# A query stage's residual additions wait tile by tile, and the router's second choice, ranks, slots and weights move from steps 2 to 4 to steps 6 to 9

## The chip, the core and the metric

The kernel runs on one core of a Trainium2 chip. The metric is the device time of one execution in microseconds (us). The core has five engines with queues of their own: TensorE (PE, matrix multiplies and transposes), VectorE (DVE), ScalarE (ACT), GpSimd (POOL) and SyncE (SP, which issues DMAs here). Engines meet only at semaphores: an instruction raises one when it is done, and another engine's queue stands still until the value that it waits for is reached.

## The reference

An audio tower of three layers: a token layer with routed experts, a linear attention with residual, and a feed-forward layer with 8 routed experts of which each token uses 2. The changed part is the query side of the attention, its residual addition, the layer norm behind it and the routing of the next layer. Cut to that:

```python
q = hidden_states @ Wq.T + bq                     # 16 heads of 128
sq = elu_plus_one(q)
qkv = jnp.einsum('bhsd,bhde->bhse', sq, kv)       # kv and k_sum come from the stage before
norm = jnp.einsum('bhsd,bhd->bhs', sq, k_sum)
attn = qkv / (norm[..., None] + EPS)
h = h + attn.transpose(0, 2, 1, 3).reshape(b, s, H * D) @ Wo.T
...
x = _layernorm(h)
probs = jax.nn.softmax(x @ gate_w.T)              # 8 experts
weights, indices = jax.lax.top_k(probs, 2)        # first choice, second choice
weights = weights / weights.sum(-1, keepdims=True)
```

## The kernel before

The program is a chain of stages with a barrier of all engines behind each: routing and experts of the token layer, keys and values, **the query stage** (`attend_phase`, tiles named `q_...`, about 700 to 1469 us of the span), then the shared expert, the routed experts and the rest of the shared expert.

The query stage works on 8 sequences (`B`) of 375 tokens, each in 3 tiles of 125 tokens (`BT`, `TP`), and 16 heads (`NH`): 128 heads in all. Its loop has a counter `n` and all engines run through the same counter. In step `n` TensorE computes the queries of head `n` (12 matmuls at L78 to L80 into `q_qp`), the output projection of head `n-3` (9 matmuls at L78 to L80 into `q_wp`, tile 0 first, tiles 1 and 2 later), the transposes of head `n-2` (L1727, out of `q_at`) and the attention of head `n-1` (L1720, L1721 into `q_op`). Every product is three matmuls, since operands are split into a high and a low part. VectorE computes in a step: `weigh` of head `n-2` (L1907 to L1910: sum `q_o`, reciprocal, scaled result `q_at`), the low part of the query features (L1899), the features of head `n` (L1894), and the low part of the turned attention (`q_a_lo`, L1915). TensorE's transposes wait for `q_at`. The queues run in the order of the loop body: what VectorE does at the end of step `n` lies ahead of `weigh` in step `n+1`.

Work that comes once for a sequence is placed by a table of numbers. `ended(n, j)` gives the sequence `s` for which `n` is 16(s+1)+j. A number `j` of 16 or more means a step of the sequence after next, so this text counts steps modulo 16: number 18 is step 2, 22 is step 6, and the loop is at that moment in the heads of a sequence `s+2`, while steps below 16 handle `s+1`.

```python
ADD, STATS, VAR, ROOT, NORM, TURN, CHOOSE, RANK, SLOT = 2, 3, 5, 6, 7, 9, 17, 19, 20
STEPS = NHEADS + SLOT + 1
```

For VectorE that means, step by step: residual additions `finish` in step 2 (L1923, three additions of 125x512 out of `q_wp`), statistics in steps 3, 4 and 5 (L1928), variance in 5, ScalarE's root in 6, `normalise` of tile 0 in 7 (L91 to L93, L1943) and of tiles 1 and 2 in 8, transposes and logits on TensorE in 9 to 16, softmax in steps 0 and 1 (L1965 to L1968), the first choice in step 1, **the second choice in step 2** (`choose(s, 1)`: L1975 to L1979, L1984, three times L1987; ten small operations), TensorE's `ranks` in step 3 (L1769, L1770), `weights` in step 3 (L1995 to L1998, four operations), `find_slots` in step 4 (L2003 to L2009, six operations). The first sequence has its routing in the steps of the third, so the second sequence (steps 16 to 31) has additions but no second choice.

Behind head 127 the loop goes on with these pieces alone. GpSimd scatters the token numbers to the slots of a sequence once `find_slots` has raised `slots_done` (L1691, six indirect DMAs at L1694). TensorE raises `wo_full` when a head's projection is done for all three tiles. `finish` waits for 16 of these for a sequence, and the first head of the next sequence waits for all three additions before it overwrites `q_wp`.

## Time and profile before

| | |
|---|---|
| median of 3 runs | 2241.68 us (2236.01 to 2250.61) |
| the profiled execution | 2251.12 us |
| its span | 2249.5 us |
| TensorE matmuls busy | 1960.0 us, 87% |
| VectorE busy | 1334.5 us, 59% |
| ScalarE busy | 1008.5 us, 45% |
| GpSimd busy | 390.9 us, 17% |
| mean granted TensorE clock | 0.93 of full speed |

Times in the trace are microseconds from the span's start. A timeline row has its start, its length, the engine, the line, the operation with the tile written and the tiles read, the count where several were merged, and in brackets the idle time of the engine before it with what ended it. PEclk is the share of full TensorE clock that was granted in a stretch.

### The profile page before, as it was taken

The page shows a single profiled execution, that of the slowest core. Times are in us where ns is not written, and L with a number is a line of the kernel's source. Part 1 is how long each engine was busy: PE and PEld are TensorE (multiplying, and loading weights), DVE is VectorE, ACT ScalarE, POOL GpSimd, SP SyncE. Part 2 cuts the span into 40 slices and gives each one's busy share as a digit, 9 for nine tenths or more (in the row PEclk, how much of TensorE's full clock was granted, in tenths as well). Part 3 has the DMA queues.
Part 4 walks back from the last instruction along what each step waited for, and adds up shares of the span by engine and source line. Part 5 has one row for each costly group of instructions (what it writes and reads, how often), then busy time and mean ns, then how long its engine had stood idle before and what let it go on. Part 6 is the DMA issues. An engine that isn't in the chain of part 4 may idle for free. (4 is left out here: it accounts for less than half of the span.)

```text
span 2249.5 us, 34399 instructions
## 1 busy us (share of the span) xinstructions
PE 1960.0 (87%) x11594; PEld 1748.8 (78%) x11594; DVE 1334.5 (59%) x2976; ACT 1008.5 (45%) x1987; POOL 390.9 (17%) x459
## 2 busy tenths in 40 slices
PE   4763999369995999999999999667899999979998
PEld 3652899247785888889888898556799999978998
DVE  5654455488854766666766767533566666634433
ACT  4752666134543544444444444221566666643111
POOL 0244322322200000110101101110211122112420
PEclk9876899679997999999999999878899999989999
DMA  6752665646624422121221211262677777739651
GB/s 187 183 125 61 191 188 167 169 129 200 190 88 145 131 72 85 36 72 56 72 86 35 72 56 42 69 160 67 221 238 240 241 242 234 233 140 252 189 151 37
DMA packets 150033, 312.25 MB, mean 139 GB/s; under 512 B 39457, under 2 KB 48193, under 8 KB 149899
## 3 DMA queue, kind: packets, MB, share of 16 engines
q1 hardware_dynamic: 103506, 218.51, 30.2%
q0 software_dynamic: 35040, 59.24, 10.7%
q10 hardware_dynamic: 11352, 32.76, 5.0%
q8 instruction: 78, 1.28, 0.3%
q14 instruction: 57, 0.46, 0.1%
HBM read 210.63 MB, written 99.62 MB: 138 GB/s over the span
## 5 line engine op out<-in xcount | busy, mean ns | idle before, releaser
L78 PE MATMUL ex_gu<-ex_x_hi,ex_w_hi 128*128 128x256 f32 x744 | 211.4, 284 | 3.8 <-issue 3.8
L80 PE MATMUL ex_gu<-ex_x_hi,ex_w_lo 128*128 128x256 f32 x744 | 211.4, 284 | 0.0
L79 PE MATMUL ex_gu<-ex_x_lo,ex_w_hi 128*128 128x256 f32 x744 | 210.7, 283 | 0.0
L78 PE MATMUL q_qp<-q_x_hi,q_wq_hi 128*128 128x376 f32 x512 | 179.5, 351 | 21.2 <-DMA q_kv<-kv_lo 18.3
L79 PE MATMUL q_qp<-q_x_lo,q_wq_hi 128*128 128x376 f32 x512 | 173.1, 338 | 0.0
L80 PE MATMUL q_qp<-q_x_hi,q_wq_lo 128*128 128x376 f32 x512 | 172.5, 337 | 0.0
L78 PE MATMUL q_wp<-q_wo_hi,q_a_hi 128*125 128x512 f32 x384 | 164.1, 427 | 0.0
L1818 ACT ACTIVATE q_o<-q_op 125x390 f32<-125x390 f32 x128 | 63.6, 497 | 223.6 <-PE q_op L1721 223.6
L79 PE MATMUL q_wp<-q_wo_lo,q_a_hi 128*125 128x512 f32 x384 | 154.8, 403 | 0.0
L1907 DVE TENSOR_TENSOR q_o<-q_op,q_o 125x390 f32<-125x390 f32 x128 | 72.3, 565 | 137.4 <-ACT q_o L1818 137.0
L80 PE MATMUL q_wp<-q_wo_hi,q_a_lo 128*125 128x512 f32 x384 | 153.2, 399 | 0.0
L1809 ACT ACTIVATE q_ex<-q_qp,q_minus 128x376 f32<-128x376 f32 x128 | 73.6, 575 | 164.7 <-PE q_qp L80 164.7
L78 PEld LDWEIGHTS ex_gu<-ex_x_hi,ex_w_hi 128*128 128x128 f32 x744 | 136.0, 183 | 5.8 <-issue 4.4
L79 PEld LDWEIGHTS ex_gu<-ex_x_lo,ex_w_hi 128*128 128x128 f32 x744 | 136.1, 183 | 1.2
L80 PEld LDWEIGHTS ex_gu<-ex_x_hi,ex_w_lo 128*128 128x128 f32 x744 | 136.2, 183 | 0.0
L1894 DVE SCALAR_TENSOR_TENSOR q_sq<-q_qp,q_more,q_ex 128x376 f32<-128x376 f32 x128 | 77.9, 609 | 84.1 <-ACT q_ex L1812 83.3
L2599 DVE TENSOR_TENSOR ex_w_lo<-ex_w_raw,ex_w_hi 128x704 fp32r<-128x704 f32 x124 | 110.1, 890 | 25.7 <-ACT ex_w_hi L2596 25.0
L1691 POOL TENSOR_TENSOR q_small<-q_small 1x1 f32<-1x1 f32 x7 | 1.3, 183 | 701.7 <-DVE rt_slots L2009 701.7
L78 PEld LDWEIGHTS q_qp<-q_x_hi,q_wq_hi 128*128 128x128 f32 x512 | 97.8, 191 | 21.8 <-issue 18.4
L2596 ACT ACTIVATE ex_w_hi<-ex_w_raw 128x704 fp32r<-128x704 f32 x124 | 96.6, 781 | 19.7 <-DMA ex_w_raw<-ffn_w 19.7
L1720 PE MATMUL q_op<-q_kv,q_q_hi 128*125 128x260 f32 x384 | 102.2, 333 | 1.4 <-DVE q_a_lo L1915 1.2
L2612 DVE TENSOR_TENSOR ex_w_lo<-ex_w_raw,ex_w_hi 128x512 fp32r<-128x512 f32 (+1 forms) x93 | 58.6, 686 | 73.7 <-ACT ex_w_hi L2609 73.7
(417 smaller groups left out, 5853.0 us busy)
## 6 DMA issues: line engine op xcount, KB each, us to landing
ex_w_raw<-ffn_w SPq DMA_DIRECT2D x31, 1408.0 KB
ex_w_raw<-ffn_w SPq DMA_DIRECT2D x31, 512.0 KB
y<-ex_y ACTq DMA_DIRECT2D x31, 512.0 KB
tok_y<-te_y SPq DMA_DIRECT2D x27, 512.0 KB
tr_raw<-tok_w ACTq DMA_DIRECT2D x18, 448.0 KB, 6.6
xT_hi<-kv_x_hi SPq DMA_DIRECT2D x8, 752.0 KB
xT_lo<-kv_x_lo SPq DMA_DIRECT2D x8, 752.0 KB
q_x_hi<-xT_hi SPq DMA_DIRECT2D x8, 752.0 KB
```

The costliest lines, as they stand in the source:

```text
L78: eng.matmul(out, w_hi, x_hi, start=first, stop=False)
L79: eng.matmul(out, w_hi, x_lo, start=False, stop=False)
L80: return eng.matmul(out, w_lo, x_hi, start=False, stop=last)
L1691: nc.gpsimd.tensor_tensor(small[:, 0:1], small[:, 1:2], small[:, 1:2], ALU.add).then_inc(summed, 1)
L1720: pe.matmul(att[:, i, :], q_hi[:, z, tk], kv[:, b % 2, :, g, :], start=True, stop=False)
L1809: a.activation(ex[:, z, :], qp[:, 0:BN], ACT.Relu, bias=minus[:, h:h + 1], scale=-1.0).then_inc(neg_done, 1)
L1818: a.activation(o[:], att[:, :, VW:2 * VW], ACT.Copy).then_inc(low_done, 1)
L1894: v.scalar_tensor_tensor(out=sq[:], in0=qp[:, 0:BN], scalar=more[:, h:h + 1], in1=ex[:, z, :], op0=ALU.add, op1=ALU.max).then_inc(sq_done, 1)
L1907: link(v.tensor_tensor(o[:], att[:, :, 0:VW], o[:], ALU.add))
L2596: nc.scalar.activation(hi, raw, ACT.Copy).then_inc(w1hi_done, 1)
L2599: nc.vector.tensor_tensor(lo, raw, hi.bitcast(F32), ALU.subtract).then_inc(w1lo_done, 1)
L2612: nc.vector.tensor_tensor(lo, raw, hi.bitcast(F32), ALU.subtract).then_inc(w2lo_done, 1)
```

## The change

Two things, in the query stage alone. First, the projection of a sequence's last head raises a semaphore for each tile (`seq_full[i]`) in place of one `wo_full`, and each of the three residual additions waits for its own tile. In the other direction TensorE's first head of the next sequence waits, tile by tile, for the addition of that tile. Second, the table is written anew: the first choice stays in step 1, the second choice goes from step 2 to 6, TensorE's ranks from 3 to 7, the slots from 4 to 8, and the weights from 3 to 9, now behind the slots. The loop has five steps more at its end, in which only such pieces are left. What each piece computes is the same.

```diff
--- before.py
+++ after.py
@@ -1471,8 +1471,9 @@
     EARLY = 1
     NHEADS = B * NH
 
-    ADD, STATS, VAR, ROOT, NORM, TURN, CHOOSE, RANK, SLOT = 2, 3, 5, 6, 7, 9, 17, 19, 20
-    STEPS = NHEADS + SLOT + 1
+    ADD, STATS, VAR, ROOT, NORM, TURN = 2, 3, 5, 6, 7, 9
+    SOFT, FIRST, SECOND, RANK, SLOT, WEIGH = 16, 17, 22, 23, 24, 25
+    STEPS = NHEADS + WEIGH + 1
     with Semaphores(nc) as sems, ExitStack() as ctx:
         def sb(name, shape, dt=F32):
             return ctx.enter_context(nc.sbuf_tensor(f"q_{name}", shape, dt))
@@ -1566,6 +1567,7 @@
         ahi_done = sem("ahi_done")
         alo_done = sem("alo_done")
         wo_full = sem("wo_full")
+        seq_full = [sem(f"seq_full{t}") for t in range(BT)]
         res_done = sem("res_done")
         stats = sem("stats")
         var_done = sem("var_done")
@@ -1606,6 +1608,14 @@
                     wq_lo[:, c].rearrange("p k n -> p (k n)")
             return wo[:, at], raw[:, i % RING, :], wo_hi[:, 2 * c:2 * c + 2, :].rearrange("p h n -> p (h n)"), \
                 wo_lo[:, 2 * c:2 * c + 2, :].rearrange("p h n -> p (h n)")
+
+        def wait_projected(eng, n):
+
+            b, h = n // NH, n % NH
+            if h == NH - 1:
+                eng.wait_ge(seq_full[BT - 1], b + 1)
+            else:
+                eng.wait_ge(wo_full, b * (NH - 1) + h + 1)
 
         block = ctx.enter_context(nc.Block())
 
@@ -1732,13 +1742,15 @@
                 pe.wait_ge(alo_done, n + 1)
                 if b == 0 and h % 2 == 0:
                     pe.wait_ge(wlo_done, PIECES.index(("o", h // 2)) + 1)
-                if h == 0 and b:
-                    pe.wait_ge(res_done, b * BT)
                 for i in tiles:
+                    if h == 0 and b:
+                        pe.wait_ge(res_done, (b - 1) * BT + i + 1)
                     tk = slice(i * TP, (i + 1) * TP)
                     mm = three(pe, wp[0:TP, i, :], a_hi[:, z, tk], a_lo[:, z, tk], wo_hi[:, h, :], wo_lo[:, h, :],
                                h == 0, h == NH - 1)
-                if BT - 1 in tiles:
+                    if h == NH - 1:
+                        mm.then_inc(seq_full[i], 1)
+                if h < NH - 1 and BT - 1 in tiles:
                     mm.then_inc(wo_full, 1)
 
             def transposes(s, k):
@@ -1826,7 +1838,7 @@
             def split_a(n):
                 act.wait_ge(at_full, n + 1)
                 if n >= 2:
-                    act.wait_ge(wo_full, n - 1)
+                    wait_projected(act, n - 2)
                 a.activation(a_hi[:, n % 2, 0:BT * TP].rearrange("p (t q) -> p t q", q=TP), at_T,
                              ACT.Copy).then_inc(ahi_done, 1)
 
@@ -1871,8 +1883,8 @@
                         split_f(ended(n, TURN + 2 * k), k)
                 if ended(n, ROOT) is not None:
                     root(ended(n, ROOT))
-                if ended(n, CHOOSE) is not None:
-                    softmax(ended(n, CHOOSE))
+                if ended(n, SOFT + 1) is not None:
+                    softmax(ended(n, SOFT + 1))
                 if START + n < len(PIECES):
                     split(START + n)
 
@@ -1918,8 +1930,8 @@
 
             def finish(s):
                 dve.wait_ge(res_in[s % 2], 32 * (s // 2 + 1))
-                dve.wait_ge(wo_full, (s + 1) * NH)
                 for i in range(BT):
+                    dve.wait_ge(seq_full[i], s + 1)
                     v.tensor_tensor(res[:, s % 2, i, :], wp[0:TP, i, :], res[:, s % 2, i, :],
                                     ALU.add).then_inc(res_done, 1)
 
@@ -2040,16 +2052,16 @@
                     normalise(ended(n, NORM), (0,))
                 if ended(n, NORM + 1) is not None:
                     normalise(ended(n, NORM + 1), (1, 2))
-                if ended(n, CHOOSE - 1) is not None:
-                    softmax(ended(n, CHOOSE - 1))
-                if ended(n, CHOOSE) is not None:
-                    choose(ended(n, CHOOSE), 0)
-                if ended(n, CHOOSE + 1) is not None:
-                    choose(ended(n, CHOOSE + 1), 1)
-                if ended(n, CHOOSE + 2) is not None:
-                    weights(ended(n, CHOOSE + 2))
+                if ended(n, SOFT) is not None:
+                    softmax(ended(n, SOFT))
+                if ended(n, FIRST) is not None:
+                    choose(ended(n, FIRST), 0)
+                if ended(n, SECOND) is not None:
+                    choose(ended(n, SECOND), 1)
                 if ended(n, SLOT) is not None:
                     find_slots(ended(n, SLOT))
+                if ended(n, WEIGH) is not None:
+                    weights(ended(n, WEIGH))
                 if START + n < len(PIECES):
                     split(START + n)
             dve.wait_ge(count_full, 1)
```

On VectorE, at steps 2 and 3 of the third sequence; `q_room` is the residual, `q_top`, `q_key`, `q_hots`, `q_both` and `q_cum` belong to the choice. Before:

```order
L1915 TENSOR_TENSOR q_a_lo<-q_op,q_a_hi 128x375
L1923 TENSOR_TENSOR q_room<-q_wp,q_room 125x512 x3
L1975 TENSOR_REDUCE q_top<-q_pr 125x3
L1976 TENSOR_TENSOR q_key<-q_pr,q_top 125x24
L1977 SCALAR_TENSOR_TENSOR q_key<-q_key,q_iota 125x24
L1978 TENSOR_REDUCE q_red<-q_key 125x3
L1979 TENSOR_TENSOR q_hots<-q_iota,q_red 125x24
L1984 TENSOR_TENSOR q_both<-q_hots 125x24
L1987 TENSOR_TENSOR q_cum<-q_cum,q_both 125x8 x3
L1907 TENSOR_TENSOR q_o<-q_op,q_o 125x390
L1908 TENSOR_SCALAR q_rn<-q_o 125x3
L1909 RECIPROCAL q_rn<-q_rn 125x3
```

After, at the same place:

```order
L1927 TENSOR_TENSOR q_a_lo<-q_op,q_a_hi 128x375
L1935 TENSOR_TENSOR q_room<-q_wp,q_room 125x512 x3
L1919 TENSOR_TENSOR q_o<-q_op,q_o 125x390
L1920 TENSOR_SCALAR q_rn<-q_o 125x3
L1921 RECIPROCAL q_rn<-q_rn 125x3
```

The ten small operations between the additions and `q_o` have gone. They now stand at the end of step 6 of the same sequence, behind `q_a_lo`:

```order
L1927 TENSOR_TENSOR q_a_lo<-q_op,q_a_hi 128x375
L1987 TENSOR_REDUCE q_top<-q_pr 125x3
L1988 TENSOR_TENSOR q_key<-q_pr,q_top 125x24
L1989 SCALAR_TENSOR_TENSOR q_key<-q_key,q_iota 125x24
L1990 TENSOR_REDUCE q_red<-q_key 125x3
L1991 TENSOR_TENSOR q_hots<-q_iota,q_red 125x24
L1996 TENSOR_TENSOR q_both<-q_hots 125x24
L1999 TENSOR_TENSOR q_cum<-q_cum,q_both 125x8 x3
L1919 TENSOR_TENSOR q_o<-q_op,q_o 125x390
L1920 TENSOR_SCALAR q_rn<-q_o 125x3
```

The slots follow in step 8, behind the normalisation of tiles 1 and 2 of the sequence ahead:

```order
L1927 TENSOR_TENSOR q_a_lo<-q_op,q_a_hi 128x375
L1955 TENSOR_SCALAR q_room<-q_room,q_mv,q_rs 125x512 x2
L2015 TENSOR_TENSOR q_pos<-q_fp,q_region 125x24
L2019 TENSOR_TENSOR q_prod<-q_hots,q_pos 125x24
L2020 TENSOR_REDUCE rt_slot_f<-q_prod 125x3
L2019 TENSOR_TENSOR q_prod<-q_hots,q_pos 125x24
L2020 TENSOR_REDUCE rt_slot_f<-q_prod 125x3
L2021 CAST rt_slots<-rt_slot_f 125x2x3
L1919 TENSOR_TENSOR q_o<-q_op,q_o 125x390
```

Between `q_a_lo` and `q_o` step 8 now holds eight operations where it had the two of `q_room`.

On TensorE, in step 3 of the third sequence, between the projection of tile 0, the turn of `q_at` and the projection of tiles 1 and 2. Before:

```order
L80 MATMUL q_wp<-q_wo_hi,q_a_lo 125x512
L1727 MATMUL q_op<-q_ident,q_at 128x125 x3
L1769 MATMUL q_fp<-q_both,q_upper 125x24
L1770 MATMUL q_fp<-q_cum,q_ones 125x24
L78 MATMUL q_wp<-q_wo_hi,q_a_hi 125x512
```

After, in step 3:

```order
L80 MATMUL q_wp<-q_wo_hi,q_a_lo 125x512
L1737 MATMUL q_op<-q_ident,q_at 128x125 x3
L78 MATMUL q_wp<-q_wo_hi,q_a_hi 125x512
L79 MATMUL q_wp<-q_wo_lo,q_a_hi 125x512
```

After, in step 7:

```order
L80 MATMUL q_wp<-q_wo_hi,q_a_lo 125x512
L1737 MATMUL q_op<-q_ident,q_at 128x125 x3
L1781 MATMUL q_fp<-q_both,q_upper 125x24
L1782 MATMUL q_fp<-q_cum,q_ones 125x24
L78 MATMUL q_wp<-q_wo_hi,q_a_hi 125x512
```

The two rank products have moved by four steps and keep their place within a step, behind the transposes.

## Rows read from the trace of the kernel before

**Rows 1.** The page's first part: busy time, share of the span, count

```profile
PE 1960.0 (87%) x11594; PEld 1748.8 (78%) x11594; DVE 1334.5 (59%) x2976; ACT 1008.5 (45%) x1987; POOL 390.9 (17%) x459
```

**Rows 2.** Windows of six steps: start:end, length, busy time per engine, PEclk, DMA

```profile
803.14:808.54 5.40, 5.40 (x31) 4.55 (x30) 3.92 (x9) 2.40 (x5) 0.00 (x0) 1.00 0.98 329
891.79:899.27 7.48, 5.84 (x35) 5.07 (x34) 5.81 (x20) 2.48 (x5) 0.00 (x0) 1.00 1.00 345
982.61:991.63 9.02, 7.40 (x35) 6.32 (x34) 6.16 (x21) 2.48 (x5) 0.00 (x0) 0.81 0.89 307
1259.36:1268.40 9.04, 7.40 (x35) 6.32 (x34) 6.18 (x21) 2.47 (x5) 0.00 (x0) 0.81 0.88 308
926.28:931.83 5.55, 5.55 (x34) 5.04 (x33) 3.46 (x10) 2.76 (x7) 0.00 (x0) 1.00 0.38 134
931.83:937.66 5.83, 5.83 (x37) 5.37 (x36) 3.11 (x9) 2.37 (x5) 0.00 (x0) 1.00 0.01 3
```

**Rows 3.** Waits of TensorE from 720 to 1430 us: total, times, longest

```profile
PE q_op L1727 <- DVE q_at L1910: 11.3, 7, 1.6
```

**Rows 4.** Timeline: steps 2 and 3 of the fourth sequence, VectorE and TensorE

```profile
978.88 0.54 DVE L1915 TENSOR_TENSOR q_a_lo<-q_op,q_a_hi 128x375 fp32r<-128x375 f32 x1
...
979.67 1.89 DVE L1923 TENSOR_TENSOR q_room<-q_wp,q_room 125x512 f32<-125x512 f32 x3 [0.25 <-PE q_wp L80]
...
981.47 0.17 DVE L1975 TENSOR_REDUCE q_top<-q_pr 125x3 f32<-125x24 f32 x1
...
983.27 0.56 DVE L1907 TENSOR_TENSOR q_o<-q_op,q_o 125x390 f32<-125x390 f32 x1
...
984.89 0.54 PE L1727 MATMUL q_op<-q_ident,q_at 125*128 125x125 f32 x3 [1.62 <-DVE q_at L1910]
...
985.27 0.30 PE L1769 MATMUL q_fp<-q_both,q_upper 125*125 125x24 f32 x2
...
985.63 0.57 PE L78 MATMUL q_wp<-q_wo_hi,q_a_hi 128*125 128x512 f32 x1
```

**Rows 5.** Timeline: VectorE in a step with no extra work

```profile
785.45 0.57 DVE L1907 TENSOR_TENSOR q_o<-q_op,q_o 125x390 f32<-125x390 f32 x1 [1.69 <-ACT q_o L1818]
```

**Rows 6.** Timeline: steps 2 and 3 of the second sequence, no second choice

```profile
799.41 0.54 DVE L1915 TENSOR_TENSOR q_a_lo<-q_op,q_a_hi 128x375 fp32r<-128x375 f32 x1
...
802.00 0.55 DVE L1907 TENSOR_TENSOR q_o<-q_op,q_o 125x390 f32<-125x390 f32 x1
...
803.64 0.51 PE L1727 MATMUL q_op<-q_ident,q_at 125*128 125x125 f32 x3
```

**Rows 7.** Timeline: VectorE in step 8 of the third sequence

```profile
923.02 0.99 DVE L1943 TENSOR_SCALAR q_room<-q_room,q_mv,q_rs 125x512 f32<-125x512 f32 x2
...
924.80 0.56 DVE L1907 TENSOR_TENSOR q_o<-q_op,q_o 125x390 f32<-125x390 f32 x1 [0.78 <-ACT q_o L1818]
```

**Rows 8.** Timeline: VectorE, the slots in step 4, fourth sequence

```profile
994.37 0.16 DVE L2003 TENSOR_TENSOR q_pos<-q_fp,q_region 125x24 f32<-125x24 f32 x1
...
995.63 0.57 DVE L1907 TENSOR_TENSOR q_o<-q_op,q_o 125x390 f32<-125x390 f32 x1
```

**Rows 9.** Timeline: behind the last head, VectorE and TensorE

```profile
1433.74 0.40 PE L80 MATMUL q_wp<-q_wo_hi,q_a_lo 128*125 128x512 f32 x1
...
1435.68 1.89 DVE L1923 TENSOR_TENSOR q_room<-q_wp,q_room 125x512 f32<-125x512 f32 x3 [1.39 <-PE q_wp L80]
...
1443.90 0.21 DVE L1935 TENSOR_SCALAR q_ve<-q_mv 125x3 f32<-125x3 f32 x1
...
1444.61 0.16 DVE L91 SCALAR_TENSOR_TENSOR q_tmp<-q_rs 125x3 f32<-125x3 f32 x1 [0.51 <-ACT q_rs L1837]
...
1446.90 0.86 PE L1754 MATMUL q_fp<-q_ident,q_room 125*128 125x125 f32 x3 [6.86 <-DVE q_room L1943]
```

**Rows 10.** Timeline: VectorE at the end of the stage

```profile
1466.18 0.16 DVE L1995 TENSOR_TENSOR q_red<-q_top 125x3 f32<-125x3 f32 x1
...
1467.34 0.18 DVE L2003 TENSOR_TENSOR q_pos<-q_fp,q_region 125x24 f32<-125x24 f32 x1 [0.39 <-PE q_fp L1770]
```

## The prediction

> **What bounds the kernel now.** TensorE, in the stage that is changed and over the span: its matmuls are busy 87% of it [rows 1]. I read the loop of the query stage step by step, from one start of ScalarE's L1809 to the next. A step takes 5.40 us, and in it TensorE is busy for all of it [rows 2]. So only steps that are longer can be shortened. Step 3 is one of them, in the third to the eighth sequence: 7.48 us in two of these six (third and eighth), 9.02 to 9.04 us in the other four [rows 2]. Above 5.40 that is 2 x 2.08 + 4 x 3.63 = 18.7 us in all.
>
> What is in it: the waits of TensorE show one sort, L1727 for `q_at` from VectorE, 11.3 us in 7 times with 1.6 at most; one of the seven is behind the last head, the other six are step 3 with 1.62 to 1.64 us each, 9.7 us [rows 3, 4]. In four of the six the granted clock over the step is 0.81 and not 1.00 [rows 2]: a stretch at 1.2 GHz follows the wait, and costs 9.02 - 7.48 = 1.54 us each, 6.2 us. The other 2.8 us (0.46 a step) are the rank products, which take 0.36 us between 985.27 and 985.63 [rows 4], and pipe gaps about the wait.
>
> Why TensorE waits: VectorE ends `q_a_lo` of step 2 at 979.42, waits 0.25 us for the projection, does three additions in 1.80 us and the ten operations of the second choice in another 1.80 us, and starts `q_o` at 983.27, 3.85 us after `q_a_lo` [rows 4]. In a step with nothing extra that gap is 1.69 us, all of it idle [rows 5]. With the additions alone, in the second sequence, it is 802.00 - 799.95 = 2.05 us, and that step 3 takes 5.40 us: no loss [rows 6, 2]. In both the turn starts 1.62 to 1.64 us behind `q_o` [rows 4, 6]. **The slack** follows: in the fourth sequence the turn is at 984.89, 2.28 us behind the step's mark 982.61 in place of 0.50 (803.64 - 803.14), so 1.78 to 1.79 late with a gap of 3.85. A gap of 3.85 - 1.79 = 2.06 us is still free. The second sequence stands on that edge.
>
> **The change part by part.**
>
> *Second choice to step 6.* Step 2 loses 1.80 us: gap 2.05, under 2.06, the wait in step 3 goes. In step 6 VectorE has nothing behind `q_a_lo` today, so the gap becomes 1.80 us at most, free as well. Gain: 1.63 us six times, and the four slow-clock stretches with it, since in the stretches of this loop without a wait the clock stays at 1.00. That is 9.8 + 6.2 = 16.0 us.
>
> *Ranks to step 7.* The products stay 0.36 us of TensorE. What they cost when nothing waits is bounded by two steps that carry extra products in the same place: transposes 5.55 (three matmuls more than 31) and logits 5.83 (six more), 0.15 and 0.43 us above 5.40 [rows 2]. I take 0.20 (four short passes, nearer to the transposes). Gain: 0.46 - 0.20 = 0.26, six times, 1.5 us; the ends are 0.0 and 1.9. Their operand is ready long before, since in VectorE's queue the choice lies ahead of the `q_at` that TensorE awaits anyway.
>
> *Slots to step 8.* Here two normalisations stand already: they leave 0.78 of 1.69 us idle, so they take 0.91 [rows 7]. The slots take 995.63 - 994.37 = 1.26 us [rows 8]. Gap 2.17 us, 0.11 over the slack: six times, 0.7 us lost, in step 9. The next transposes also wait for the slots' first operation, which again lies ahead of that `q_at`. Step 4 is relieved, without effect. Bounds: 0 (the operations overlap a little at their start) and 0.3 each, 1.8 us.
>
> *Weights to step 9*, behind one low part (L1948, 0.54 us): 0.77 us more [rows 10] leave the gap below 1.69. Nothing. GpSimd's six scatters start four steps later and nobody in the stage waits for them. SyncE's queue issues what it did, and its stores of the sum wait for the last addition, which comes no later.
>
> *Waits tile by tile.* In the loop tile 0's projection is done early in the step, tile 2's at the 0.25 us wait [rows 4]. With its own semaphores the first addition starts directly behind `q_a_lo` and the third finds its tile ready: the gap of step 2 falls from 2.05 to about 1.75. That is inside the slack already, so 0 us. If each wait broke the overlap of the additions (1.80 us for three that take 1.89), 0.2 us would come back and the gap would be 2.0, still 0. The three waits of TensorE in place of one are all fulfilled by then: 0 to 0.05 us seven times.
>
> *Behind the last head* a chain of single pieces runs, VectorE nearly without idle time. The projection of tile 0 ends at 1434.14 but its addition starts at 1435.68 together with the others [rows 9]; with own waits only the third addition is left behind 1435.68, which saves two of three, 1.20 us. From the additions' end (1437.48) to the variance (1443.90) stand also the second choice, the weights and the slots of the seventh sequence, 1.80 + 0.77 + 1.26 = 3.83 us [rows 4, 8, 9, 10], which all leave. The choice comes back behind the variance. There VectorE waits 0.51 us for ScalarE's root [rows 9], so 1.80 - 0.51 = 1.29 us stay in the chain. The slots come back before the turn at 1446.90 with their first operation only, 0.2 us; the rest, and the weights, lie beside the products and ScalarE's copies. Sum: -1.20 - 3.83 + 1.29 + 0.2 = -3.5 us. At the very end the weights of the last sequence cover TensorE's ranks today: 0.77 us of work, then 0.39 us idle before the slots [rows 10]. Behind the slots they have no cover: +0.77 us, since VectorE's end lets the barrier go. Together -2.8 us.
>
> **Sum.** -16.0 - 1.5 + 0.7 - 2.8 = -19.6 us. From the profiled 2251.12 that is 2231.5. The profiled execution lies 9.4 us above the median of the three runs, for reasons outside this sum, so I take the same difference off the median: 2241.7 - 19.6 = **2222 us**, -0.9%.
>
> **The rivals.**
>
> *The clock is given back more often* (0.28). The same wait of 1.6 us was followed by 1.2 GHz four times of six here. If the executions behind the median had it six times, the gain is 2 x 1.54 = 3.1 us larger: -22.7, 2219 us. The Trainium skill ("TensorE: Matmul & The Clock Gate", section "What's actually happening") says that the chip's look at TensorE's activity is not tied to the program's start, so that the same kernel differs from run to run; by that four of six is one draw, and a gain of 13.4 to 22.7 us is in reach of this trace alone. Four of six against two of six in this trace agrees with it.
>
> *Less clock to give back* (0.08). If it was none of six in those executions: -19.6 + 6.2 = -13.4, 2228 us.
>
> *The wait moves to step 9* (0.09). The slots' 0.11 us is thin; if the gap is 2.4 and the clock falls behind each wait, six times 0.3 + 1.54 come back against 0.7 counted: +10.3 us, 2232 us. Against it: the fall of the clock followed waits of 1.6 us here, and none is seen behind the shorter ones.
>
> *Slower* (0.03). One mechanism: the slack of 2.06 us was read in step 3, where TensorE has no other early work. If steps 7 and 9 had so little slack that both the choice (gap 1.80) and the slots (2.17) make TensorE wait like step 3 today, it pays twice: 12 x 3.63 = 43.6 in place of 18.7, less 2.8 behind the heads: +22 us, 2264. It decides from a slack below about 0.2 us in both steps. Against it: step 9's turn is on its mark with normalisation and transposes.
>
> *The change does not do what it says* (0.02). If the choice is not what makes `q_at` late but the loads that run in the same step (DMA share 0.89 and more [rows 2]), the wait stays: about -3, 2239 us. The second sequence has such a load too, share 0.98, and 5.40 us [rows 2].
>
> **How the numbers follow.** The forecast has 0.50, with its own range of 2216 to 2228: the bounds of the small terms (some 2 us) and the scatter of a median of runs that lie 14.6 us apart. The rivals have 0.28, 0.08, 0.09, 0.03 and 0.02. About 1% is what a measurement of this kernel can tell from no change, 22.4 us. Faster by more than that: half of the first rival (0.14), whose gain lies just at that bound, and of the forecast what scatter of the two medians carries over it, some 0.4 of it (0.20); with a little of the others 0.35. Within 1%: 0.61. Slower: 0.04. The range from 2212 to 2234 takes in the first four cases and leaves the last two and the scatter's ends.
>
> **What would show it.** Right: step 3 of the third to eighth sequence at 5.40 us and clock 1.00; no wait for `q_at` of over 0.3 us in the loop; step 7 at 5.5 to 5.8 us; step 8 or 9 longer by about 0.1 us; from head 127's projection to the first turn of the last sequence's normalised tiles some 3.5 us less; the stage from 700 to 1469 us shorter by 16 to 23 us. Wrong: waits for `q_at` in steps 7 or 9, a clock below 1.00 there, or the stage shorter by this much and a later stage longer by as much, since it starts at another moment.

## The result and the profile after

The changed kernel takes 2224.8 us in the median of 8 runs (2217.94 to 2231.58) against 2242.98 us of the kernel before (8 runs, 2236.01 to 2251.18). The ratio is 0.9916, with a 95% interval of 0.9898 to 0.9933: 18 us or 0.84% faster. The profiled execution took 2231.44 us with a span of 2229.8 us, 19.7 us less span than before.

The page's busy time of TensorE answers to [rows 1]:

```profile
PE 1953.0 (88%) x11594; PEld 1744.0 (78%) x11594; DVE 1331.8 (60%) x2976; ACT 1008.9 (45%) x1987; POOL 391.6 (18%) x459
```

TensorE is busy 7.0 us less, though it does the same matmuls. Most of that is the slow clock: a step 3 at 0.81 has 7.40 us of busy time and one at 1.00 has 5.84 [rows 2], four times 1.56 us, 6.2 in all. The windows answer to [rows 2]. They are step 3 of the second, third and fourth sequence, then steps 7 and 9 of the third; columns as there:

```profile
802.60:808.01 5.41, 5.41 (x31) 4.64 (x30) 3.59 (x9) 2.38 (x5) 0.00 (x0) 1.00 0.98 340
891.26:896.67 5.41, 5.41 (x31) 4.63 (x30) 3.61 (x9) 2.38 (x5) 0.00 (x0) 1.00 1.00 340
980.29:985.69 5.40, 5.40 (x31) 4.63 (x30) 3.60 (x9) 2.38 (x5) 0.00 (x0) 1.00 0.99 324
912.88:918.50 5.62, 5.62 (x35) 5.16 (x34) 3.95 (x13) 2.37 (x5) 0.00 (x0) 1.00 0.00 0
923.89:929.52 5.63, 5.63 (x34) 4.96 (x33) 4.50 (x14) 2.86 (x6) 4.72 (x4) 1.00 0.46 133
```

Step 3 is a plain step in every sequence now, with 31 matmuls, no idle time and clock 1.00. Step 7 holds the four passes of the rank products (35 matmuls) and takes 5.62 us. Step 9 takes 5.63 us where it took 5.55 [rows 2]. The view of the waits, from 720 to 1400 us, has no row of TensorE's matmuls any more. Before, the same window has 9.8 us in six waits; the 11.3 us in seven of [rows 3] run to 1430 us and take in one behind the last head. The timeline of VectorE and TensorE at steps 2 and 3 of the fourth sequence, as [rows 4]:

```profile
976.59 0.54 DVE L1927 TENSOR_TENSOR q_a_lo<-q_op,q_a_hi 128x375 fp32r<-128x375 f32 x1
...
977.04 1.88 DVE L1935 TENSOR_TENSOR q_room<-q_wp,q_room 125x512 f32<-125x512 f32 x3
...
978.84 0.55 DVE L1919 TENSOR_TENSOR q_o<-q_op,q_o 125x390 f32<-125x390 f32 x1
...
980.79 0.49 PE L1737 MATMUL q_op<-q_ident,q_at 125*128 125x125 f32 x3
```

The reader is to see that the first addition starts before `q_a_lo` has ended, and that `q_o` follows the three additions without a pause: they just fill the gap. Gap from the end of `q_a_lo` to the start of `q_o`: 1.71 us, where it was 3.85. Step 8 of the third sequence, as [rows 7, 8]:

```profile
920.64 0.99 DVE L1955 TENSOR_SCALAR q_room<-q_room,q_mv,q_rs 125x512 f32<-125x512 f32 x2
...
921.55 0.17 DVE L2015 TENSOR_TENSOR q_pos<-q_fp,q_region 125x24 f32<-125x24 f32 x1
...
922.83 0.56 DVE L1919 TENSOR_TENSOR q_o<-q_op,q_o 125x390 f32<-125x390 f32 x1
...
924.45 0.31 PEld L1737 LDWEIGHTS q_op<-q_ident,q_at 125*128 125x128 f32 x3 [0.33 <-DVE q_at L1922]
```

Two normalisations and the slots, a gap of 2.10 us (922.83 less 920.73, the end of `q_a_lo`), and the weights for the next turn are loaded late, after 0.33 us of waiting for `q_at`.

Adding up the stretches of both profiled executions, by the start of ScalarE's first operation of a head (L1809 before, L1821 after) and the first DMA of the next stage, in us:

| stretch | before | after | difference |
|---|---|---|---|
| span's start to head 0 | 699.97 | 697.43 | -2.54 |
| head 0 to head 16 | 86.97 | 88.95 | +1.98 |
| head 16 to head 127 | 633.32 | 616.73 | -16.59 |
| head 127 to the first turn of normalised tiles | 26.64 | 22.52 | -4.12 |
| that turn to the next stage | 22.95 | 24.81 | +1.86 |
| next stage to the span's end | 779.6 | 779.3 | -0.3 |

In the first two rows the change moves nothing that has begun. Their lengths differ as much between kernels that are equal there: in the six variants of the changed kernel below that are the same up to head 16 the first is 690.83 to 697.82 us and the second 86.03 to 89.09, and a second profile of the kernel before has 695.43 and 86.86. So the rows that the change does act on give -16.59 - 4.12 + 1.86 = -18.85 us. The whole stage, from head 0 to the next stage, is 753.0 us and was 769.9, 16.9 less.

### The profile page after: what moved, and what is told of

It is laid out like the page before. It is cut to its first block and busy times, and to the rows that moved or that the text cites. A ratio compares the mean times of both kernels' runs of the same rounds, so it can differ in the third digit from the quotient of the medians.

```text
span 2229.8 us, 34399 instructions
## 1 busy us (share of the span) xinstructions
PE 1953.0 (88%) x11594; PEld 1744.0 (78%) x11594; DVE 1331.8 (60%) x2976; ACT 1008.9 (45%) x1987; POOL 391.6 (18%) x459
## 3 DMA queue, kind: packets, MB, share of 16 engines
q8 instruction: 78, 1.28, 0.3%
## 5 line engine op out<-in xcount | busy, mean ns | idle before, releaser
L80 PE MATMUL ex_gu<-ex_x_hi,ex_w_lo 128*128 128x256 f32 x744 | 210.8, 283 | 0.0
L80 PE MATMUL q_qp<-q_x_hi,q_wq_lo 128*128 128x376 f32 x512 | 173.5, 339 | 0.0
L80 PE MATMUL q_wp<-q_wo_hi,q_a_lo 128*125 128x512 f32 x384 | 151.3, 394 | 0.0
L1821 ACT ACTIVATE q_ex<-q_qp,q_minus 128x376 f32<-128x376 f32 x128 | 73.8, 576 | 167.2 <-PE q_qp L80 167.2
L80 PEld LDWEIGHTS ex_gu<-ex_x_hi,ex_w_lo 128*128 128x128 f32 x744 | 135.5, 182 | 0.0
```

What stands on the lines that cost most here:

```text
L80: return eng.matmul(out, w_lo, x_hi, start=False, stop=last)
L1821: a.activation(ex[:, z, :], qp[:, 0:BN], ACT.Relu, bias=minus[:, h:h + 1], scale=-1.0).then_inc(neg_done, 1)
```

## The experiments

Steps, waits and gaps below were read as in the prediction: the gap is from the end of `q_a_lo` to `q_o`, the turn's place is from ScalarE's mark of the step (L1809, or its like) to the first transpose.

**Each half alone.** The first kernel keeps the tile-wise waits and takes the old table:

```diff
-    SOFT, FIRST, SECOND, RANK, SLOT, WEIGH = 16, 17, 22, 23, 24, 25
-    STEPS = NHEADS + WEIGH + 1
+    SOFT, FIRST, SECOND, RANK, SLOT, WEIGH = 16, 17, 18, 19, 20, 19
+    STEPS = NHEADS + SLOT + 1
```

> The residual additions wait tile by tile, the table of steps is that of before. My theory (slack of 2.06 us between q_a_lo and q_o, TensorE waits for what goes beyond it): the gap in step 3 falls from 3.85 to about 3.50 us, so each of the six waits falls from 1.63 to about 1.28 us, 2 us in the loop, and the chain behind the last head loses 1.2 us: 3 us less than before in all if the slow clock follows four of the waits again, up to 9 us less if it follows none. Rival (the tile-wise waits do the work, the moved steps are hidden anyway): some 18 us less than before, no wait in step 3.

Measured: 2239.74 us against 2251.48 us of the kernel before on that chip, ratio 0.9956 (0.9941 to 0.997). Window of step 3 of the fourth sequence:

```profile
978.47:985.60 7.13, 5.85 (x35) 5.08 (x34) 5.88 (x19) 2.48 (x6) 0.00 (x0) 1.00 0.99 344
```

TensorE's waits for `q_at` are 1.28 to 1.30 us long, the gap is 3.51 us, the turn 1.44 us later than in a plain step, the step 7.12 to 7.14 us in all six, and the clock stays at 1.00 in all six. From head 16 to head 127 it takes 625.07 us, 8.3 less than the kernel before: six times 0.34 and four falls of the clock of some 1.55. So the tile-wise waits are not idle where VectorE is late: they take 0.34 us off each wait, as 2.05 - 1.71 says, and in this profile the slow clock went with them. What follows from that about the clock comes below. The rival's 18 us are excluded. The median lies 11.7 us under the kernel before, 6.7 to 13.3 by the interval. That is more than the 3 us that were expected with four falls and in reach of the 9 us without any, which suggests few falls in the unprofiled executions too.

The second keeps the new table and puts the old waits back:

```diff
-                    if h == NH - 1:
-                        mm.then_inc(seq_full[i], 1)
-                if h < NH - 1 and BT - 1 in tiles:
+                if BT - 1 in tiles:
                     mm.then_inc(wo_full, 1)
...
+                dve.wait_ge(wo_full, (s + 1) * NH)
                 for i in range(BT):
-                    dve.wait_ge(seq_full[i], s + 1)
```

> The new table of steps with the old waits of the residual additions. My theory: gap of step 3 back at 2.05 us, on the edge of the slack, no wait there, step 3 at 5.40 us; the loop from head 16 to head 127 as in the changed kernel (16.6 us less than before), behind the last head 1.2 us more than the changed kernel: 17 us less than before. Rival (the tile-wise waits do the work): 2 us less than before or none.

Measured: 2234.3 us, ratio 0.9925 (0.9898 to 0.9952).

```profile
980.02:985.42 5.40, 5.40 (x31) 4.55 (x30) 3.95 (x9) 2.43 (x6) 0.00 (x0) 1.00 0.98 321
```

Gap 2.05 to 2.07 us in step 3 of all seven sequences, the turn in its place, steps of 5.40 to 5.42 us. Heads 16 to 127 take 616.61 us, as with both halves (616.73). The first turn comes 1.32 us later than in the changed kernel (23.84 against 22.52 us behind head 127). In the loop the table does all of it and the tile-wise waits nothing. Behind the last head these save their 1.2 to 1.3 us.

**Is it VectorE's time in that place, and how much is free?** The changed kernel with extra small operations behind the additions, each waiting for the one before like those of the choice; `extra` is a tile that nobody reads, and the list is by sequence:

```diff
                 if ended(n, ADD) is not None:
                     finish(ended(n, ADD))
+                    ib = iota[:].unsqueeze(1).broadcast_to((TP, BT, E))
+                    for _ in range([1, 2, 3, 4, 6, 8, 10, 0][ended(n, ADD)]):
+                        link(v.tensor_tensor(extra[:], ib, ib, ALU.add))
```

> The changed kernel with 1, 2, 3, 4, 6, 8, 10 and 0 extra small operations of VectorE (125x24, 0.215 us each from start to start, into a tile that nobody reads) behind the residual additions of step 2, for the sequences in this order; the last three fall behind or near the end of the heads. It measures the slack and the price of a wait. My theory: gap = 1.71 + 0.215 k - up to 0.1; no wait in step 3 for k = 1, at most 0.1 us for 2, then 0.3, 0.5, 0.9, 1.4 and 1.8 us, each microsecond over 2.06 lengthening the step by one; the clock falls behind the long ones alone (k = 8 and 10), with 1.5 us each. Rival (the loads that run in the same step made the wait, or the choice's results and not its time): step 3 stays at 5.41 us for all k.

Measured (one execution, 2232.03 us), windows of step 3 with 1, 2, 3, 6 and 10 extra operations:

```profile
795.99:801.39 5.40, 5.40 (x31) 4.63 (x30) 3.81 (x9) 2.37 (x6) 0.00 (x0) 1.00 1.00 325
884.69:890.10 5.41, 5.41 (x31) 4.55 (x30) 4.05 (x9) 2.48 (x5) 0.00 (x0) 1.00 1.00 334
973.77:979.39 5.62, 5.50 (x31) 4.57 (x30) 4.27 (x11) 2.48 (x6) 0.00 (x0) 1.00 0.98 321
1152.47:1158.72 6.25, 5.48 (x31) 4.55 (x30) 4.83 (x12) 2.47 (x6) 0.00 (x0) 1.00 0.98 339
1332.63:1339.79 7.16, 5.50 (x31) 4.56 (x30) 5.60 (x16) 2.48 (x5) 0.00 (x0) 1.00 0.28 87
```

| extra operations | 1 | 2 | 3 | 4 | 6 | 8 | 10 |
|---|---|---|---|---|---|---|---|
| gap | 1.91 | 2.13 | 2.35 | 2.56 | 3.00 | 3.43 | 3.87 |
| turn's place | 0.50 | 0.59 | 0.78 | 1.01 | 1.43 | 1.88 | 2.33 |
| step | 5.40 | 5.41 | 5.62 | 5.83 | 6.25 | 6.71 | 7.16 |

Up to a gap of 2.05 (2.07 with the table alone) the turn keeps its place; beyond, it moves by what the gap has more. The step itself grows only from about 2.14 on: ahead of the attention products TensorE has another pause of 0.14 us, which takes up the first tenth. Between the starts of the last projection product and the first attention product lie 0.38 us with one extra operation and 0.24 with two. Each further 0.215 us costs 0.21 us. The clock fell behind none of the waits, not even the ones with 8 and 10 operations, where I had expected it. Step 3 did not stay at 5.41, so the rival that puts the wait on the loads beside it is out: their share of the DMA engines is the same in all rows but the last.

The same with ten operations in the second to the seventh sequence, so that the six gaps are those of the kernel before (`[0, 10, 10, 10, 10, 10, 10, 0]`):

> The changed kernel with ten extra small operations of VectorE behind the residual additions of step 2, in the second to the seventh sequence, so that step 3 of the third to the eighth has the gap it had before, 3.87 us, with results that nobody uses. My theory (it is VectorE's time in that place alone that TensorE waits for): each of the six steps 3 goes from 5.41 to about 7.16 us, 10.5 us more than the changed kernel, ratio to before about 0.9965 if the clock stays high, 0.999 if it falls behind four of the waits. Rival (the choice's own dependencies, as the ranks behind them, made the wait): as the changed kernel, ratio 0.992.

Measured: 2234.83 us against 2243.46, ratio 0.9959 (0.9942 to 0.9976). Waits of TensorE from 720 to 1400 us, and step 3 of the fourth sequence:

```profile
PE q_op L1738 <- DVE q_at L1923: 9.9, 6, 1.6
```

```profile
974.38:981.51 7.13, 5.49 (x31) 4.56 (x30) 5.58 (x15) 2.48 (x5) 0.00 (x0) 1.00 0.98 344
```

Gap 3.87 and steps of 7.13 to 7.15 us in all six; heads 16 to 127 take 627.18 us, 10.45 more than in the changed kernel, of 10.5 expected. Operations without any meaning bring the wait back, and with it 0.43 of the 0.84%. The other half, the slow clock and the ranks behind the wait, did not come back.

**Behind which waits does the clock fall?** First the kernel before once more, on another chip:

> The kernel before, profiled a second time, on another chip: how often the clock falls behind the six waits of step 3. If the fall hangs on chance, another number than four of six; if it hangs on the kernel's own rhythm, again four or all that lie at the same distance from each other. The waits themselves 1.6 us each, six times, in both cases.

Step 3 of the third, fourth and eighth sequence:

```profile
887.15:894.62 7.47, 5.83 (x35) 5.07 (x34) 5.81 (x20) 2.48 (x5) 0.00 (x0) 1.00 0.99 346
977.89:986.94 9.05, 7.39 (x35) 6.36 (x34) 6.34 (x21) 2.47 (x5) 0.00 (x0) 0.81 0.89 308
1347.05:1356.11 9.06, 7.41 (x35) 6.32 (x34) 6.19 (x20) 2.48 (x6) 0.00 (x0) 0.81 0.27 82
```

Five of six this time: the fourth to the eighth sequence. Waits of 9.9 us in six times. The four stretches at 1.2 GHz of the first profile and the five of this one each lie 92.16 us apart. A sequence with a fall in it takes 92.2 to 92.4 us from step 3 to step 3, nearly the same. Heads 16 to 127 take 634.86 us, 1.54 us more than with four.

Then the kernel before with the rank products moved away from the wait, by one step, and the slots with them:

```diff
-    ADD, STATS, VAR, ROOT, NORM, TURN, CHOOSE, RANK, SLOT = 2, 3, 5, 6, 7, 9, 17, 19, 20
+    ADD, STATS, VAR, ROOT, NORM, TURN, CHOOSE, RANK, SLOT = 2, 3, 5, 6, 7, 9, 17, 20, 21
```

> The kernel before with TensorE's rank products in step 4 and the slots in step 5: the wait of 1.63 us in step 3 stays, but no short products follow it. In the runs so far the clock fell behind 9 of 12 such waits of the kernel before and behind none of 6 waits of 1.8 us that had no rank products behind them. Theory A (the fall needs the pause and the short products together): clock 1.00 in all six steps 3, each about 7.1 us, some 6 us less than the kernel before, ratio 0.9965 to 0.998. Theory B (the pause alone, by chance of its moment): two to six falls, ratio 1.000.

Measured: 2245.01 us against 2246.72, ratio 0.999 (0.9973 to 1.0006). Steps 3 and 4 of the fourth sequence:

```profile
974.41:981.53 7.12, 5.48 (x31) 4.55 (x30) 6.17 (x20) 2.48 (x5) 0.00 (x0) 1.00 0.98 337
981.53:987.12 5.59, 5.59 (x35) 5.14 (x34) 3.59 (x9) 2.37 (x5) 0.00 (x0) 1.00 0.18 68
```

The waits are all there (gap 3.84 to 3.87) and the clock is 1.00 in all six steps 3, of 7.09 to 7.14 us. In the trace that is what theory A said; how much it proves comes below. In the time it is not what I wrote: I had left out what the move costs elsewhere. The slots now meet the statistics and the variance in step 5, and six new waits of 0.42 us stand in step 6. So heads 16 to 127 take 629.45 us, 3.9 less than in the first profile before: the six steps 3 are 8.3 us shorter (6.2 of it the four falls), the steps 4 with the ranks 1.3 longer and the steps 6 3.0 longer. The pieces behind the last head take 2.0 us more (51.59 against 49.59), among them a store that lands late. That leaves under 2 us; the ratio agrees with it, but its interval has no change at all in it too. Whether the unprofiled executions had no falls either isn't known.

The opposite case, the old table and tile-wise waits with two extra operations, so that the wait is a little longer than before and the ranks stand behind it:

```diff
-    SOFT, FIRST, SECOND, RANK, SLOT, WEIGH = 16, 17, 22, 23, 24, 25
+    SOFT, FIRST, SECOND, RANK, SLOT, WEIGH = 16, 17, 18, 19, 20, 19
...
+                    ib = iota[:].unsqueeze(1).broadcast_to((TP, BT, E))
+                    for _ in range([0, 2, 2, 2, 2, 2, 2, 0][ended(n, ADD)]):
+                        link(v.tensor_tensor(extra[:], ib, ib, ALU.add))
```

> The old table with tile-wise waits of the residual additions and two extra small operations of VectorE behind them in the second to seventh sequence: gap 3.94 us, a wait of 1.88 us in step 3, with the rank products behind it as in the kernel before. Tile-wise waits without the two operations had waits of 1.45 us with the rank products behind and no fall of the clock. Theory A (pause and short products together, long enough): the falls are back, three or more of six, steps 3 of 9.1 us. Theory B (tile-wise waits or the length of a whole sequence decide it): no fall, steps of 7.55 us.

Step 3 of the third and the fourth sequence (one execution, 2240.70 us):

```profile
882.71:890.28 7.57, 5.84 (x35) 5.08 (x34) 6.22 (x21) 2.48 (x5) 0.00 (x0) 1.00 0.98 343
973.53:982.65 9.12, 7.38 (x35) 6.42 (x34) 6.45 (x22) 2.48 (x5) 0.00 (x0) 0.81 0.83 294
```

Four of six again, steps of 9.12 to 9.13 us; the two without take 7.57 and 7.55. The waits for `q_at` are 1.71 to 1.74 us long and not 1.88. The expectations of this and the last kernel also put earlier waits too high: the 1.45 us of the tile-wise waits are 1.28 to 1.30, and the six of 1.8 us without ranks are 1.64 to 1.65.

Before these are added up, one thing has to be looked at that none of the runs was made for: the moment. In each of the thirteen profiles all changes of the granted clock, in every stage, lie on one regular beat (to 0.001 us). So in each profile it can be told when the next moment of the beat came behind the end of a wait, also where the clock did not fall. The first fall of the kernel before, as two short windows in step 3 of the fourth sequence, columns as [rows 2]:

```profile
985.80:985.86 0.06, 0.06 (x1) 0.06 (x1) 0.06 (x1) 0.06 (x1) 0.00 (x0) 1.00 0.24 100
985.87:985.93 0.06, 0.06 (x1) 0.03 (x1) 0.06 (x1) 0.06 (x1) 0.00 (x0) 0.50 1.43 602
```

The wait ended at 984.89 [rows 4] and the clock fell at 985.86, 0.97 us later. In the order of the sequences, from the third to the eighth, the next moment came this long behind the end of the wait; the bold ones are falls:

| kernel | wait | ranks behind it | us from the wait's end to the next moment |
|---|---|---|---|
| before | 1.62 to 1.64 | yes | 3.02, **0.97**, **0.89**, **0.75**, **0.68**, 0.47 |
| before, second profile | 1.64 to 1.66 | yes | 3.22, **1.20**, **1.13**, **0.94**, **0.83**, **0.68** |
| old table, two extra operations | 1.71 to 1.74 | yes | 3.37, **1.29**, **1.21**, **1.01**, **0.81**, 0.53 |
| tile-wise waits alone | 1.28 to 1.30 | yes | 0.25, 1.99, 0.39, 2.10, 0.50, 2.21 |
| ten extra operations | 1.64 to 1.65 | no | 2.14, 0.08, 1.54, 2.89, 0.92, 2.28 |
| ranks one step later | 1.61 to 1.64 | no | 2.07, 2.99, 0.68, 1.64, 2.71, 0.30 |

With ranks behind a wait of 1.62 us or more the clock fell 13 times of 13 where the moment came 0.68 to 1.29 us behind its end, and in none of the other five (0.47, 0.53 and 3.02 to 3.37). The range is read off the falls themselves, and no such wait had a moment between 1.29 and 3.02. So what looks like chance, four or five of six, is the moment. It also says why the falls follow one another: with a fall a sequence takes 92.2 to 92.5 us, a little more than the 92.16 us from fall to fall, so the moment comes 0.07 to 0.28 us earlier behind each wait until it comes too early. The 13 falls are three such rows and not 13 draws.

It leaves less of the other two conditions than the counts suggest. Of the 1.28 us waits none met such a moment, so that shorter waits are safe is not shown. Of the waits of 1.6 us without ranks, the ladder's longest among them (1.66 us, moment at 2.33), one met it, in the seventh sequence of the kernel with ten extra operations (0.92 us), and a second, in the kernel with the ranks one step later, stands just at the edge (0.675, against 0.677 for the earliest fall). The one that met it:

```profile
1246.61:1253.76 7.15, 5.50 (x31) 4.57 (x30) 5.60 (x16) 2.48 (x6) 0.00 (x0) 1.00 0.99 346
```

```profile
1248.92 0.54 PE L1738 MATMUL q_op<-q_ident,q_at 125*128 125x125 f32 x3 [1.65 <-DVE q_at L1923]
```

The clock stayed at 1.00 there. The ladder's shorter wait of 1.22 us, also without ranks, met one at 0.96 and had no fall either. That speaks for the short rank products having a part in the fall, but it is one wait of full length. The kernel with the ranks one step later, built to decide it, had no wait clearly inside the range, so its theory B is not excluded.

**The tail.** In the changed kernel the fourth high part (L1856) behind the last head waits for a store. ScalarE's row:

```profile
1439.02 0.48 ACT L1856 ACTIVATE q_f_hi<-q_fp 128x375 fp32r<-128x375 f32 x1 [4.29 <-DMA fT_lo<-q_f_lo]
```

The three before it wait 3.29 to 4.32 us, all for TensorE. To see what the store is held up by, this kernel leaves out the six scatters of the seventh sequence's token numbers, so these tokens are missing from the routed experts' list, and the wait for all scatters further on counts six fewer:

```diff
             for s in range(B - 1):
...
+                if s == B - 2:
+                    continue
                 for r in range(2):
...
-            pool.wait_ge(ids_out, 16 * 2 * NT)
+            pool.wait_ge(ids_out, 16 * 2 * (NT - BT))
```

> The changed kernel without the six scatters of the seventh sequence's token numbers (its tokens are missing from the list for the routed experts). In the changed kernel the fourth high part behind the last head waits 4.29 us, until a store of turned features has landed, 1.0 us longer than the three others wait for TensorE. Theory A (the scatters, which now start behind the last turn and no longer ahead of it, hold that store up): the fourth wait is 3.3 us as the others and the stretch from the first turn to the next stage 23.8 us in place of 24.8. Theory B (the stores of the sum and of the normalised rows, which now lie closer together, do it): the wait stays over 4 us.

Measured (one execution, 2225.40 us):

```profile
1429.39 0.48 ACT L1858 ACTIVATE q_f_hi<-q_fp 128x375 fp32r<-128x375 f32 x1 [3.29 <-PE q_fp L1768]
```

The wait is 3.29 us and for TensorE, the stretch from the first turn to the next stage 23.81 us. That is theory A, to the tenth. With the new table and these scatters the store is late in all six profiles, and without them there in neither of two. It isn't the new table alone that brings it about: the kernel before with tile-wise waits alone (4.47 us) and with the ranks one step later (5.84) wait for the store too. The kernel before itself (3.35, 3.29) and the one with waits and ranks (3.39) lose 0.1 us to it at most, though all four have these scatters. Where scatters and stores meet hangs on their moment to a microsecond or so, and what decides it I did not find.

Two attempts to have that microsecond. Weights in step 7, ahead of the slots:

```diff
-    SOFT, FIRST, SECOND, RANK, SLOT, WEIGH = 16, 17, 22, 23, 24, 25
-    STEPS = NHEADS + WEIGH + 1
+    SOFT, FIRST, SECOND, RANK, SLOT, WEIGH = 16, 17, 22, 23, 24, 23
+    STEPS = NHEADS + SLOT + 1
```

> The changed kernel with the weights in step 7, ahead of the slots, in place of step 9. My theory: in step 7 a gap of 1.04 + 0.77 us = 1.8 us fits under the slack of 2.06, so the loop stays as it is; at the end of the stage the weights cover TensorE's ranks again and it is 0.8 us shorter. Ratio to before 0.9912 to 0.992, not to be told from the changed kernel by the median. Rival (the slack in step 7 is smaller than in step 3): waits for q_at in step 8, six times 0.3 us or more.

Measured: 2232.09 us, ratio 0.9911 (0.9893 to 0.993). The loop stays (616.78 us, turn in its place in step 8, gap 1.90 to 1.94). The stage did not get shorter: the weights of the seventh sequence now stand in the chain ahead of the last normalisations, and the first turn comes 0.81 us later (23.33), while the late store waits 5.09 us and hides what the end gains (24.80). A miss, for two reasons of which I had seen neither.

Weights of the last sequence alone ahead of its slots, and the scatters of the seventh sequence moved to the next stage, to those of the eighth:

```diff
-            for s in range(B - 1):
+            for s in range(B - 2):
                 pool.wait_ge(slots_done, s + 1)
...
                 if ended(n, SLOT) is not None:
+                    if ended(n, SLOT) == B - 1:
+                        weights(B - 1)
                     find_slots(ended(n, SLOT))
...
-                    for t in range(NT - BT, NT):
+                    for t in range(NT - 2 * BT, NT):
                         pool.indirect_dma_start(ids_d, ...)
```

> The changed kernel with two edits behind the last head: the weights of the last sequence stand ahead of its slots, and the scatters of the seventh sequence are issued with those of the eighth in the next stage. My theory: the end of the stage is 0.8 us shorter, and another 1.0 us if the scatters hold up the store: from the first turn to the next stage 23.0 us in place of 24.8, the loop as it is. In the median 1.8 us of 2225, not to be told from the changed kernel: ratio to before 0.991. Rival (six more scatters at the start of the next stage delay its loads): the time comes back there.

Measured: 2230.62 us against 2243.46, ratio 0.9948 (0.993 to 0.9966). The tail does what was expected, 23.09 us from the first turn and the fourth wait at 3.29. But from the next stage's first matmul to the routed experts it takes 114.9 us, against 102.8 to 107.7 in the nine other profiles so far. The 1.7 us are given back several times over. The rest of that pair alone, the last weights ahead of the slots:

```diff
                 if ended(n, SLOT) is not None:
+                    if ended(n, SLOT) == B - 1:
+                        weights(B - 1)
                     find_slots(ended(n, SLOT))
-                if ended(n, WEIGH) is not None:
+                if ended(n, WEIGH) is not None and ended(n, WEIGH) < B - 1:
                     weights(ended(n, WEIGH))
```

> The changed kernel with one edit: the weights of the last sequence stand ahead of its slots. My theory: from the first turn behind the last head to the next stage 24.0 us in place of 24.8 (or less where the fourth high part waits less for its store), the next stage as in the changed kernel, 104 to 108 us from its first matmul to the routed experts, against 114.9 with the scatters moved there. In the median not to be told from the changed kernel: ratio to before 0.991 to 0.992. Rival (the next stage's 10 us more in the run with moved scatters came from its start being earlier, not from the scatters): 112 us or more here too.

Measured: 2224.69 us against 2246.72, ratio 0.9903 (0.9883 to 0.9923). Next stage 105.9 us, so the moved scatters are what is left to explain the 114.9; the two intervals of the ratio do not overlap. Counted from head 127 its next stage starts only 0.3 us earlier than in the changed kernel, though, and 1.7 us earlier with the moved scatters. Against the earlier start as the cause speaks the kernel without the seventh scatters: it starts that stage 1.0 us earlier and takes 105.2. From the first turn 24.56 us and not 24.0, since the late store takes 4.77 us here: 0.5 us more of it than in the changed kernel (4.29), and 24.81 - 0.77 + 0.48 gives 24.5. Its interval overlaps with that of the changed kernel; a gain of under 1 us cannot be told by either.

## Why the prediction was right, point by point

**The step that was cut.** That 18.7 us stand above 5.40 in the six steps 3: after the change they take 32.45 us together and took 51.08, so 18.6 are gone. The slack of 2.06 us came from one late and one on-time step; the table alone and the ladder of extra operations find it between 2.07 and 2.13 at the turn, and at 2.14 for the step. The second sequence did stand on the edge, and so did every sequence with the table alone (2.05 to 2.07, no loss).

**The choice in step 6** costs nothing: the turn of step 7 keeps its 0.50, with gaps of 1.70 to 1.72. The bound said 1.80; the first small operation starts before `q_a_lo` has ended. **The ranks**: step 7 takes 5.61 to 5.66 us, 0.21 to 0.25 above a plain step, six times 1.4 us together. I took 0.20 each from the neighbours with three and six extra products.

**The slots in step 8**: gap 2.10 where I had 2.17, turn 0.05 to 0.07 late, and six steps 9 together 33.74 us in place of 33.09, 0.65 us of 0.7. The sum hit it for half a reason. It took the whole 0.11 us as the turn's lateness, and the turn is only 0.05 to 0.07 late. The rest lies in the turn itself: its three transposes take 0.38 us to the next product's start and took 0.33 (924.46 to 924.84, before 926.78 to 927.11; in the changed kernel 0.33 us of waiting for `q_at` stand ahead of their weights). These six waits of the weight loads are also just over the 0.3 us that the prediction allowed; a matmul does not wait.

**The loop's sum** was -16.0 - 1.5 + 0.7 = -16.8; measured -16.59.

**The tile-wise waits** gave nothing in the loop and 1.3 us behind it, as worked out. The prediction did not say that they also work where VectorE is late (8 us alone). That is a gain that the table takes first, and so the halves do not add: 8.3 us of the loop and 16.7 us alone, 16.6 together.

**Behind the last head** the sum was -3.5 and +0.77. The chain to the first turn shortened by 4.12 us:

```profile
1417.17 1.95 DVE L1935 TENSOR_TENSOR q_room<-q_wp,q_room 125x512 f32<-125x512 f32 x3
...
1419.03 1.87 DVE L1940 BATCH_NORM_STATS2 q_st<-q_room 125x6 f32<-125x512 f32 x3
...
1421.59 0.17 DVE L1947 TENSOR_SCALAR q_ve<-q_mv 125x3 f32<-125x3 f32 x1
1421.67 0.17 DVE L1987 TENSOR_REDUCE q_top<-q_pr 125x3 f32<-125x24 f32 x1
...
1423.44 0.15 DVE L91 SCALAR_TENSOR_TENSOR q_tmp<-q_rs 125x3 f32<-125x3 f32 x1
...
1425.39 0.18 DVE L2015 TENSOR_TENSOR q_pos<-q_fp,q_region 125x24 f32<-125x24 f32 x1
...
1425.63 0.89 PE L1766 MATMUL q_fp<-q_ident,q_room 125*128 125x125 f32 x3 [1.02 <-DVE q_pos L2015]
```

The additions start at 1417.17, before the last projection has ended, and the statistics follow at once. The choice begins at 1421.67, 0.08 us behind the start of the variance's last operation. The root's end no longer shows: `newton` at 1423.44 waits for nothing but its turn in the queue. The 4.12 us add up from four places. From the last projection's evacuation on, the additions end 1.29 us earlier (1.04 behind the last start of L80 and not 2.33), where the prediction had 1.20. The pieces that left the chain had been put at 3.83, and the choice takes (1423.44 - 1421.59) - (1444.61 - 1443.90) = 1.14 us [rows 9], where I had 1.29. The 0.2 us for the slots' first operation did not come: from `newton`'s first operation to the turn it is 1425.63 - 1423.44 = 2.19 us, 0.10 less than before (1446.90 - 1444.61, [rows 9]). From the additions' end to the variance it is 2.56 us where it was 6.42, 3.86 less. Together -1.29 - 3.86 + 1.14 - 0.10 = -4.11. The end of the stage, as [rows 10]:

```profile
1447.11 0.18 DVE L2015 TENSOR_TENSOR q_pos<-q_fp,q_region 125x24 f32<-125x24 f32 x1 [1.13 <-PE q_fp L1782]
...
1448.39 0.16 DVE L2007 TENSOR_TENSOR q_red<-q_top 125x3 f32<-125x3 f32 x1
```

VectorE waits 1.13 us uncovered for the ranks, then does the slots and the weights: +0.77 us, as said. What I had not seen is the store held up by the scatters, 1.0 us. "GpSimd's six scatters start four steps later and nobody in the stage waits for them" holds for the loop and not behind it. So this half came to -2.3 and not -2.8 us.

**The time.** 2222 us forecast, 2224.8 measured; 19.6 us forecast, 19.7 in the profiles and 18.2 in the medians. The 19.7 are nearer than the working deserves: where the change acts the profiles have 18.85 us, and the other 0.86 come from parts that it doesn't touch. The stage's 16.9 us less lie near the low end of the 16 to 23 that the prediction named, since head 0 to head 16 happened to be 1.98 us longer.

The rival on the clock was rightly a rival: the kernel before had five falls in its second profile. The Trainium skill ("TensorE: Matmul & The Clock Gate", section "What's actually happening") says that the chip's look at TensorE's activity is not tied to the program's start. The traces agree: in the three profiles with ranks behind waits of 1.6 us or more the span starts 0.6, 1.6 and 2.4 us behind a moment of the beat. And the moment decides, 13 of 13 against 0 of 5 above. But "the same wait of 1.6 us was followed by 1.2 GHz four times of six" took each wait as a draw of its own, and the prediction took "six times" and "none of six" as the ends. The three profiles have four, five and four falls, in unbroken rows, and in all three the row starts in the fourth sequence: by head 0 they are 0.8, 0.7 and 0.6 us behind a moment, nearly alike. What brings them together there was not looked into. Whether the rank products are needed as well is not settled.

The rival that let the wait move to step 9 and the slower one had their conditions unmet: no wait of TensorE's matmuls is left in the loop. The one that the change does not do what it says is refuted by the ladder.

## What to carry to other kernels

Read the slack of the waiting engine in one step that is late and one that is just on time, and place each small piece where gap plus piece stays under it; four steps earlier or later cost nothing when nobody needs the result. A wait's price is more than its length: look at the clock behind it, and count falls that follow one another in a loop as one event, not as many. When a piece moves, follow its DMAs to the places where the cover is thin, above all to the last pieces of a stage and the start of the next.

## What the runs showed of the hardware

TensorE's granted clock went from 1.00 to 0.50 of full speed, 2.4 to 1.2 GHz, behind a pause of 1.62 to 1.74 us with four short products (24 columns) directly behind it, in 13 of 18 cases. All changes of the clock in a profile lie on one regular beat; the 13 falls are the cases where its next moment came 0.68 to 1.29 us behind the pause, the other five had it at 0.47, 0.53 or 3.02 to 3.37 us. Without the short products there was no fall in 13 pauses of 1.61 to 1.66 us, but only one of them clearly met such a moment (0.92 us), and none of the six pauses of 1.28 to 1.30 us did. Each fall cost 1.54 to 1.58 us. A loop whose round is about as long as a whole number of beats falls again and again: here every 92.16 us, with rounds of 92.2 to 92.5.

A store of another queue landed later where GpSimd had six indirect DMAs of 125 rows of 4 bytes each at about the same time: the wait for it was 4.29 to 6.02 us in eight profiles with them, 3.29 in the two that leave them out there, but 3.29 to 3.39 in three that have them. Six more of them at the start of a stage went with 114.9 us for a stretch of 102.8 to 107.7 us, in one profile.
